# TensorE multiplies the rounded identity during the normalizations; the causal stage's loads and clearing move into the normalization ahead

### Which function is being tuned?

```python
h = h + L0_attn(layernorm(h))                # relative attention
u = layernorm(h)                             # x of the next block
x = u
n = x * rsqrt(mean(x * x) + 1e-6) * ln1_w    # RMS norm: the second normalization of the pair
q, k, v = n @ wq.T, n @ wk.T, n @ wv.T
q = q * cos + rotate_half(q) * sin           # rope
k = k * cos + rotate_half(k) * sin
att = softmax(where(causal, q k^T / 4, -1e30))
x = x + (att @ v) @ wo.T
x = x + experts(rmsnorm(x, ln2_w))
h = h + x
h = h + L1_attn(layernorm(h))
h = h + L1_ffn(h)                            # begins with a layernorm with gamma and beta
```

### What does the change do?

`idle_products` is new: TensorE multiplies the 128x128 identity, rounded to the replicated-single format, with itself repeated four times (512 columns), into PSUM bank 7, and nobody reads the outcome. `normalize_twice` (two calls) issues 36 of them, `normalize` (two calls) 22. The first `normalize_twice` also takes the causal stage's five loads on SyncE and its clearing on GpSimd. The tiles concerned are now allocated ahead of that normalization. The rows of ones in KS and the constant columns of Vall move from VectorE to GpSimd; the rows of ones stay in `causal_constants`, ahead of GpSimd's first sum.

```diff
+def idle_products(m, passes):
+    for _ in range(passes):
+        m.nc.tensor.matmul(m.bank(7), m.ident_r[:], bcast(m.ident_r[:], [P, QT, P], 1), start=True, stop=True)

-def normalize_twice(m, src, dst, eps, eps_again, gamma=None, beta=None, once=None):
+def normalize_twice(m, src, dst, eps, eps_again, gamma=None, beta=None, once=None, early=None):
...
                 sp.dma_start(affine[:, k * D:(k + 1) * D], v.partition_broadcast(P)).then_inc(loaded, 16)
+            if early:
+                early.load(sp)
+        @block.gpsimd
+        def _(pool):
+            if early:
+                early.clear(pool)
+        @block.tensor
+        def _(pe):
+            idle_products(m, 36)
...
 (normalize)
+        @block.tensor
+        def _(pe):
+            idle_products(m, 22)
...
+class CausalEarly:
...
+    def load(self, sp):
+        for tile, name in self.loads:
+            sp.dma_start(tile[:], self.a[name]).then_inc(self.loaded, 16)
+    def clear(self, pool):
+        nc, V = self.m.nc, self.Vall[:].rearrange("p (b k t w) -> p b k t w", b=B, k=2, t=TPB)
+        for t in self.cleared_tiles:
+            nc.gpsimd.memset(t[:].bitcast(F32), 0.0).then_inc(self.zeroed, 1)
+        nc.gpsimd.memset(V[:, :, :, :, 16:17], 1.0)
+        nc.gpsimd.memset(V[:, :, :, :, 17:32], 0.0)
...
 (causal_constants)
         @block.sync
-            for tile, name in ((wqk, "causal_qk"), (wv, "causal_v"), (rope, "rope_table"), (C, "causal_out"), (mask, "causal_mask")):
-                sp.dma_start(tile[:], a[name]).then_inc(loaded, 16)
             sp.wait_ge(cleared, 2 * len(KS))
...
         @block.gpsimd
-            for t in QS + KS:
-                nc.gpsimd.memset(t[:].bitcast(F32), 0.0).then_inc(zeroed, 1)
+            pool.wait_ge(early.zeroed, len(QS + KS))
+            for n, t in enumerate(KS):
+                for half in (0, D):
+                    nc.gpsimd.memset(t[half:half + 1, :].bitcast(F32), 1.0).then_inc(cleared, 1)
+            pool.wait_ge(cleared, 2 * len(KS))
...
         @block.vector
-            nc.vector.memset(V[:, :, :, :, 16:17], 1.0)
-            nc.vector.memset(V[:, :, :, :, 17:32], 0.0)
-            dve.wait_ge(zeroed, len(QS + KS))
-            for t in KS:
-                for half in (0, D):
-                    nc.vector.memset(t[half:half + 1, :].bitcast(F32), 1.0).then_inc(cleared, 1)
             dve.wait_ge(loaded, 80)
...
 (the tower)
-        normalize_twice(m, m.H, Y, LN_EPS, RMS_EPS, gamma=a["ln1_w"], once=X)
...
-            causal_constants(m, a, Y, R, Vall, QS, KS, C, mask, q_in, k_in)
+            with ExitStack() as before:
+                early = CausalEarly(m, a, QS, KS, Vall, C, mask, before)
+                normalize_twice(m, m.H, Y, LN_EPS, RMS_EPS, gamma=a["ln1_w"], once=X, early=early)
+                causal_constants(m, early, Y, R, Vall, QS, KS, q_in, k_in)
```

More of the change, by code:

```diff
@@ L685, with __init__, causal_constants @@
     projected, load, constants, bounced = False, None, (), None
-def causal_constants(m, a, Y, R, Vall, QS, KS, C, mask, q_in, k_in):
+class CausalEarly:
+    def __init__(self, m, a, QS, KS, Vall, C, mask, c):
+        self.m, self.a, self.cleared_tiles, self.Vall = m, a, QS + KS, Vall
+        self.wqk, self.wv = m.sbuf("early_wqk1", [D, 2 * 96], F32, c), m.sbuf("early_wv1", [D, 32], F32, c)
+        self.rope = m.sbuf("early_rope", [96, 2 * S], F32, c)
+        self.loads = ((self.wqk, "causal_qk"), (self.wv, "causal_v"), (self.rope, "rope_table"), (C, "causal_out"), (mask, "causal_mask"))
+        self.loaded, self.zeroed = m.sem("early_loaded1"), m.sem("early_zeroed1")
+    def load(self, sp):
[7 more added lines that the diff above has]
+        nc.gpsimd.memset(V[:, :, :, :, 17:32], 0.0)
+def causal_constants(m, early, Y, R, Vall, QS, KS, q_in, k_in):
     nc, tag = m.nc, m.stage("cconst")
@@ L694, in causal_constants @@
     with ExitStack() as c:
-        wqk, wv = m.sbuf(tag + "_wqk", [D, 2 * QK], F32, c), m.sbuf(tag + "_wv", [D, 32], F32, c)
-        rope = m.sbuf(tag + "_rope", [QK, 2 * S], F32, c)
+        wqk, wv, rope, loaded = early.wqk, early.wv, early.rope, early.loaded
         XT = [m.sbuf(f"{tag}_XT{k}", [D, BANK], F32, c) for k in range(2)]
         products = [m.sbuf(f"{tag}_products{k}", [QK, 2 * BANK], F32, c) for k in range(2)]
-        loaded, turned, copied, made, valued, multiplied, kept_v, summed, rounded_s, split, cleared, zeroed = (
-            m.sem(tag + n) for n in ("_loaded _turned _copied _made _valued _multiplied _kept_v _summed _rounded _split "
-                                     "_cleared _zeroed").split())
+        turned, copied, made, valued, multiplied, kept_v, summed, rounded_s, split, cleared = (
+            m.sem(tag + n) for n in ("_turned _copied _made _valued _multiplied _kept_v _summed _rounded _split _cleared").split())
         block = c.enter_context(nc.Block())
```

### What does the profiler show before the change?

The page is one execution under the profiler, slowest core; times in us unless marked ns, Lnnn a source line. Parts: engine busy times, 40 slices in busy tenths (PEclk is TensorE's granted clock), DMA queues, the critical chain, the costliest instruction groups (busy, mean ns, idle before and its releaser), DMA issues. The chain is left out here.

```text
span 2874.5 us, 44444 instructions
## 1 busy us (share of the span) xinstructions
PE 2462.8 (86%) x16536; PEld 1420.4 (49%) x16536; DVE 1803.0 (63%) x3657; ACT 1305.1 (45%) x2521; POOL 464.2 (16%) x1186
## 2 busy tenths in 40 slices
PE   5488888888885888866867999999999999999667
PEld 4356666665663444434434555555555554555343
DVE  6555555555554688847765666666666666666444
ACT  2134444444443166643332555555555555555434
POOL 3423333333333122220000000000000000000000
PEclk9589999999997599977986999999999999999879
DMA  3713113330201322100000000000000000000000
GB/s 133 169 29 53 26 29 53 53 52 4 51 1 29 55 34 35 12 27 1 1 4 6 2 2 2 2 2 2 2 2 2 2 2 2 2 2 2 2 19 14
DMA packets 38132, 66.25 MB, mean 23 GB/s; under 512 B 24817, under 2 KB 26177, under 8 KB 32897
## 3 DMA queue, kind: packets, MB, share of 16 engines
q1 hardware_dynamic: 37922, 63.41, 11.4%
HBM read 30.68 MB, written 10.49 MB: 14 GB/s over the span
## 5 line engine op out<-in xcount | busy, mean ns | idle before, releaser
L1356 DVE TENSOR_REDUCE wide_part<-psum 128x1 f32<-128x512 f32 x1024 | 655.9, 682 | 156.5 <-PE psum L1339 150.9
L569 ACT ACTIVATE wide_probs<-psum 128x512 f32<-128x512 f32 x1024 | 528.8, 603 | 375.2 <-PE psum L1351 373.5
L536 PE MATMUL psum<-wide_probs,X 128*64 128x512 f32 x2048 | 495.7, 605 | 0.0
L1183 DVE TENSOR_REDUCE relative_part<-psum 128x1 f32<-128x512 f32 x360 | 233.1, 687 | 120.2 <-PE psum L1155 62.5
L1339 PE MATMUL psum<-XH,wide_QH 64*128 64x512 f32 x1024 | 241.4, 464 | 29.4 <-DVE wide_part L1356 28.7
L536 PEld LDWEIGHTS psum<-wide_probs,X 128*64 128x64 f32 x2048 | 124.3, 136 | 231.9 <-issue 148.7
L676 POOL TENSOR_TENSOR H<-H,wide_scaled 128x256 f32<-128x256 f32 x64 | 47.4, 741 | 1156.6 <-DVE wide_scaled L617 1156.6
L1346 PE MATMUL psum<-wide_QH,XH 64*128 64x512 f32 x512 | 201.5, 394 | 0.0
L1350 PE MATMUL psum<-wide_QH,XL 64*128 64x512 f32 x512 | 201.3, 393 | 0.0
L1351 PE MATMUL psum<-wide_QH,XL 64*128 64x512 f32 x512 | 201.1, 393 | 0.0
L1347 PE MATMUL psum<-wide_QH,XH 64*128 64x512 f32 x512 | 201.0, 393 | 0.0
(11 more groups left out here) (347 smaller groups left out, 5020.9 us busy)
## 6 DMA issues: line engine op xcount, KB each, us to landing
rel_L<-turned SPq DMA_DIRECT2D x32, 512.0 KB, 11.9
turned<-rel_L SPq DMA_DIRECT2D x32, 256.0 KB, 2.6
rel_Q<-rel_R SPq DMA_DIRECT2D x48, 128.0 KB, 5.8
rel_K<-rel_R SPq DMA_DIRECT2D x48, 128.0 KB, 6.2
causal_Q<-turned SPq DMA_DIRECT2D x42, 128.0 KB, 5.3
causal_K<-turned SPq DMA_DIRECT2D x18, 128.0 KB, 5.9
rel_R<-tokens_dram SPq DMA_DIRECT2D x4, 512.0 KB, 5.5
early_turn<-rel_turn_dram SPq DMA_DIRECT2D x1, 2048.0 KB, 9.5
```

What stands on the lines that cost most here:

```text
L536: last = nc.tensor.matmul(m.bank(O_BANK)[g * W:(g + 1) * W, seen:], ops.values_of(i.g, i.y * GROUP + r), probs[(i.cycle * GROUP + r) % AHE ...
L569: nc.scalar.activation(probs[n % AHEAD][:, seen:], m.bank(S0 + n % SBANKS)[:, seen:], ACT.Exp).then_inc(exp_done, 1)
L1183: return nc.vector.tensor_reduce(out, bank, axis=AX.X, op=ALU.max)
L1356: ops.maximum = lambda i, r, bank, out: nc.vector.tensor_reduce(out, bank, axis=AX.X, op=ALU.max)
```

### What were the times without the change?

| what | us |
|---|---|
| median of 3 runs (lowest, highest) | 2877.41 (2877.25, 2880.54) |
| the profiled execution's own time | 2876.19 |
| its span in the profile | 2874.5 |
| TensorE busy (share of the span) | 2462.8 (86%) |
| VectorE busy | 1803.0 (63%) |
| ScalarE busy | 1305.1 (45%) |
| GpSimd busy | 464.2 (16%) |
| mean granted TensorE clock | 0.929 of full |

### Faster or slower?

New time over old: 0.9953, so close to no change.

| what | before | after |
|---|---|---|
| median (lowest, highest), 5 runs each | 2877.25 (2875.49, 2880.54) | 2864.25 (2858.24, 2866.80) |
| the profiled execution's own time | 2876.19 | 2858.24 |
| its span | 2874.5 | 2856.5 |
| mean granted TensorE clock | 0.929 | 0.938 |
| GpSimd busy | 464.2 | 472.2 |

The ratio is 0.9953 with a 95% interval of 0.9942 to 0.9964: 13 us less, and the interval allows 10.4 to 16.7.

A forecast was written before the change was run, and what follows sets the result against it. The prediction saw nothing computing between the first normalization and the causal constants, with TensorE waiting for the mask's load. Its sum was 2877.4 - 11.2 (wait) + 1 (slowed VectorE step) = 2867 us, range 2853 to 2870.

The forecast's parts named there:

- the wait: Between first normalization and causal constants: TensorE's first turn, released by the mask's load, would start at 913.3 instead of 924.5, minus 11.2 us.
- a VectorE step held up by GpSimd's clearing: In the first normalization: one small VectorE step on scalars would be delayed by GpSimd's clearing, adding about 1 us.
- The other three normalizations: Normalizations after the first: they end in waits or short transposes and would change by less than a microsecond each.
- the mask's load: Load releasing TensorE's first turn in the causal constants; issued at about 897, it would land well inside the 16 us normalization.
- The clock: First normalization: 36 products take 8.6 us, ending some 5 us or more early, or up to 17 without raising the clock.
- a clock that holds for part of the stage: Causal constants: doubted, allowed for only by the range's low end; full clock would shrink their 50 us by perhaps 15.

### Why was the prediction right, and which of its steps was not?

The kernel takes 13 us less (ratio 0.9953, interval 0.9942 to 0.9964) because the causal constants start their work sooner: their loads and their clearing now run beside a normalization that leaves SyncE and GpSimd idle, and the rows of ones, which VectorE wrote ahead of its first product, have passed to GpSimd. Counted from the start of that normalization, TensorE's first turn (transposition) in the causal constants comes after 17.2 us instead of 27.7 and VectorE's first product after 22.9 instead of 33.9. From the start of the normalization to the attention behind the causal constants the trace has 80.2 us before and 69.8 after. With the loads and the clearing moved and the products left out, the stretch is 69.8 us and the ratio 0.9955; with the products alone it is 80.3 us and the ratio 0.9998. The products, which raise the clock and end too early, contribute nothing that can be measured.

- **The sum.** Predicted were 11.2 us less for the wait, 1 us more for a VectorE step held up by GpSimd's clearing, hence 2867 us in a range from 2853 to 2870. Measured were 2864.25 us. The first turn followed the normalization's start by 27.7 us before, 16.2 with the loads moved alone, and 17.2 with the clearing moved too: 11.5 less for the wait and 1.0 more for the step, which took 1.22 us instead of 0.18. The other three normalizations were put at less than a microsecond each, and that held: with the products alone, the stretches from one normalization's first sum to the next one's took 363.5, 224.9 and 1218.0 us, against 363.4, 224.9 and 1218.0 before.
- **The step that failed.** The prediction put the whole 11.2 us down to the mask's load, and gave the clearing a price but no share of the gain. The clearing was a second wait, hidden behind the first. The rows below are from the timeline before the change: TensorE had the input of VectorE's first product done at 930.08 us, VectorE's last row of ones ended at 930.75, and the product started at 930.78. With the loads alone moved, TensorE began as early, but VectorE's first product still came 34 us after the normalization's start, as before; TensorE got its rounds ahead and then stood for 7.3 us, the two stages took 76.1 us, and the ratio was 0.9982, some 5 us. With the clearing and the rows of ones alone moved the ratio was 1.0002. Neither half is worth 10 us; the pair is. The total came out because the change moves both; the sum as it was argued rested on the load alone, so in this step it came out by luck. The clearing and the rows of ones were always moved together, so what each is worth by itself is not shown.

```profile
899.16 0.18 DVE L234 TENSOR_SCALAR norm_stat<-norm_stat 128x32 f32<-128x32 f32 x1
...
926.36 3.72 PE L741 MATMUL psum<-cconst_XT,cconst_wqk 64*96 64x512 f32 x4
...
928.99 1.76 DVE L770 MEMSET causal_K<- 1x2048 f32 x1 [0.48 <-issue]
...
930.78 1.28 DVE L779 TENSOR_TENSOR cconst_products<-psum,cconst_rope 96x512 f32<-96x512 f32 x2
```

- **The clock.** Predicted was that the products either raise the clock and end too early, or don't raise it. The first came true: they took 11.3 us, between the 8.6 and 17 that were forecast; the clock rose within the first stretch of 2 us shown below, TensorE was idle from 907.7, and at 914 the clock was at 0.50. The Trainium skill, "TensorE: Matmul & The Clock Gate", section "What's actually happening", says that the gate knows a half rate of 1.2 GHz and a full one of 2.4 GHz, and its section "HAM oscillation — how this bites in real kernels" that a wait for data can put the array back at half rate ahead of the next batch. The trace agrees: 0.50 and 1.00, and the first turn cold after 6.0 us without work. In these rows of the table by stretches of the changed kernel (busy us of PE, PEld, DVE, ACT and POOL) the clock is the third number from the end.

```profile
902.00:904.00 2.00, 2.00 (x9) 1.57 (x9) 1.88 (x5) 1.90 (x3) 2.00 (x2) 0.87 1.03 238
...
906.00:908.00 2.00, 1.69 (x8) 1.07 (x6) 1.97 (x2) 0.00 (x0) 0.19 (x1) 1.00 0.79 186
908.00:910.00 2.00, 0.00 (x0) 0.00 (x0) 1.97 (x3) 0.00 (x0) 0.00 (x0) 1.00 0.00 0
```

- **An argument that was too strong.** The prediction doubted that the clock would help in this stage, one reason being that a TensorE which is busy throughout had not raised it there; its range alone allowed for a clock that holds for part of the stage. With 58 products instead of 36 in the first normalization, which end 2.4 us before the stage's first turn, the stage began at full clock and kept it for nearly 10 us, until TensorE stood for 2 us; a round took 3.25 us instead of 6.2. Not raising a clock and not holding it are two questions.
- **What is left over.** The profiled executions differ by 18.0 us, and only 10.5 lie in the two stages (0.4 lie ahead of them). Of the other 7.1, 3.7 lie behind the start of the fourth normalization, and most of that is the spread of single executions: the clock's rises and falls land differently in each. The last mixture shows it. In the trace before, its activations start between 2766.2 and 2863.0, 96.8 us; in the kernel with the products alone between 2771.4 and 2865.0, 93.6 us, and that kernel is not faster. The changed kernel has 93.2 (2751.9 to 2845.1), the one without products 93.3 (2755.4 to 2848.7). So the profiled execution before was the odd one there, by over 3 us, and that is no part of the change. In the trace before the clock fell twice in that stage. Another 2.0 us lie at the head of the wide attention, and these may belong to the change. From the first to the last of its 64 reductions to a row maximum that stage took 1124.4 to 1124.6 us in the three kernels whose clearing stays in the causal constants, and 1122.1 to 1122.4 in the four whose clearing is moved. The clock rose there 16.8 us after the first of them in the kernel before and 11.1 us after it in the changed one; why is not known. The median's 13 us and the traces' 10.5 us both lie within the interval of the ratio; where the difference comes from can't be settled by these runs.

These are the rows by tile of the last mixture, of the kernel before and then of the one with the products alone (shortest, median and longest duration in ns; first and last start in us).

```profile
L1826 ACT ACTIVATE gelu_raised<-psum,gelu_b x64: 678/684/688, 2766.2 to 2863.0; 128x512 f32<-128x512 f32 x64
```

```profile
L1840 ACT ACTIVATE gelu_raised<-psum,gelu_b x64: 678/684/688, 2771.4 to 2865.0; 128x512 f32<-128x512 f32 x64
```

### What carries over to other kernels?

A stage that opens with loads and clearing can have both done in the stage ahead, where the engines that do them stand idle; but look behind the wait that the profile names for a second one that ends at nearly the same moment, since moving one of two paid 4.1 of 10.5 us here, or nothing. Work that only warms TensorE is worth what the clock still is when the next real product starts: 6.0 us without work ahead of that product lost the clock here, 2.4 us did not. Even then the clock was kept for 10 us only, and the gain could not be told in the kernel's time.

### What did the runs show of the hardware?

- GpSimd's clearing slows some VectorE operations and not others. Beside it the step on scalars (128x32 from SBUF to SBUF) took 1.22 us instead of 0.18, with or without products on TensorE, and ended when the clearing in progress did (899.97 and 899.94 us in the changed kernel); the two subtractions of 128x1024 elements with two inputs in SBUF took 2.36 us together, before and after. The Trainium skill, "GPSIMD Engine Reference", section "Specifications", says that GpSimd's SBUF interfaces are shared with VectorE, with contention for VectorE instructions in a two-port mode or with two SBUF inputs. The slow scalar step would fit the two-port mode, but no row shows the mode that it ran in. The two SBUF inputs alone did not slow the subtractions, beside a clearing that reads nothing. Beside a GpSimd addition, which reads, a VectorE subtraction of 96x512 elements with two SBUF inputs took 1.77 us (at 963.17 in the changed kernel) against 0.69 with GpSimd idle (at 965.09).
- The same causal products that ran 46 us at half clock without raising it, TensorE busy throughout, ran at full clock for nearly 10 us when the clock was up as they began, as it was with 58 products instead of 36 ahead of them.
